# Causal attention: score products in four quarters of the array, two halves per bank, the clip on GpSimd, and a new order of work

**Profiler page.** How to read it: one execution, slowest core, us unless ns; L and a number is a source line. 1 busy time by engine, 2 the same in 40 slices (tenths; PEclk the granted TensorE clock), 3 DMA queues, 4 the chain that set the end, 5 groups by cost and what they waited for, 6 DMA issues and landing times.

```text
span 920.7 us, 23158 instructions
## 1 busy us (share of the span) xinstructions
PE 819.5 (89%) x8800; PEld 623.9 (68%) x8800; DVE 709.2 (77%) x1544; ACT 484.9 (53%) x1156; POOL 535.5 (58%) x439
## 2 busy tenths in 40 slices
PE   4788956798976899999999789989999999996996
PEld 1344424577764787878877568867778787774885
DVE  3689763477756988888888578788888888884894
ACT  3434320355644666666666444356666666653541
POOL 3376662145325777777777443467677776773441
PEclk9999985555556999999999889999999999997999
DMA  9100000021200000000000000000000000000011
GB/s 285 35 1 0 1 1 0 16 45 36 73 4 1 2 2 2 2 2 2 2 2 2 2 1 1 2 1 2 2 3 2 2 1 3 2 2 1 23 35 34
DMA packets 27835, 14.66 MB, mean 16 GB/s; under 512 B 17792, under 2 KB 25088, under 8 KB 27728
## 3 DMA queue, kind: packets, MB, share of 16 engines
q1 hardware_dynamic: 27056, 12.32, 5.0%
q10 hardware_dynamic: 672, 0.88, 0.3%
HBM read 11.10 MB, written 2.10 MB: 14 GB/s over the span
## 4 chain that ended last, share of the span: by engine, by line
PE 70%; DVE 11%; POOL 9%; ACT 5%; issue 4%; DMA 0%; POOLq 0%; DVEq 0%; ACTq 0%
PE ps L1018 7%; PE ps L1007 7%; PE ps L990 6%; PE ps L1051 6%; PE ps L1066 5%; PE ps L992 5%; PE ps L991 5%; PE ps L1038 4%; PE ps L1333 4%; PE ps L232 3%; PE ps L645 2%; PE ps L1309 2%; PE ps L1029 2%; POOL a_acc L466 2%; PE ps L1310 2%
## 5 line engine op out<-in xcount | busy, mean ns | idle before, releaser
L1241 POOL TENSOR_TENSOR c_rot<-c_rsum,c_inv 128x1024 f32<-128x1024 f32 x64 | 121.9, 1905 | 113.1 <-ACT c_inv L1134 107.8
L1233 POOL TENSOR_TENSOR c_rsum<-c_rcos,c_rsin 128x512 f32<-128x512 f32 x128 | 160.5, 1276 | 20.1 <-DVE c_rsin L1162 19.9
L1161 DVE TENSOR_TENSOR c_rcos<-ps,c_costab 128x512 f32<-128x512 f32 x128 | 87.9, 687 | 8.9 <-ACT c_sq L1086 8.9
L990 PE MATMUL ps<-wqkv_hi,c_x_hi 128*128 128x512 f32 x192 | 83.8, 436 | 11.7 <-DVE c_x_lo L1182 11.3
L1162 DVE TENSOR_TENSOR c_rsin<-ps,c_sintab 128x512 f32<-128x512 f32 x128 | 87.2, 681 | 0.0
L1148 DVE TENSOR_REDUCE c_ssum<-c_prob 128x8 f32<-128x512 f32 x64 | 43.9, 686 | 51.8 <-ACT c_prob L1126 51.8
L1097 ACT ACTIVATE c_x_hi<-ps 128x128 fp32r<-128x128 f32 x64 | 17.7, 277 | 118.0 <-PE ps L1030 118.0
L1190 DVE TENSOR_REDUCE c_ss<-c_sq 128x16 f32<-128x1024 f32 x64 | 77.4, 1209 | 0.0
L992 PE MATMUL ps<-wqkv_hi,c_x_lo 128*128 128x512 f32 x192 | 77.4, 403 | 0.0
L1018 PE MATMUL ps<-lwo,c_oT 128*128 128x128 f32 x512 | 75.8, 292 | 1.6 <-ACT c_oT L1118 1.6
L991 PE MATMUL ps<-wqkv_lo,c_x_hi 128*128 128x512 f32 x192 | 77.1, 401 | 0.0
(11 more groups left out here) (182 smaller groups left out, 2014.2 us busy)
## 6 DMA issues: line engine op xcount, KB each, us to landing
b_ctxT<-in_ctxT SPq DMA_DIRECT2D x8, 256.0 KB, 2.9
ctxpad<-in_ctx SPq DMA_DIRECT2D x32, 64.0 KB, 2.6
out<-Y SPq DMA_DIRECT2D x8, 256.0 KB, 2.3
wqkv<-in_wqkv SPq DMA_DIRECT2D x2, 768.0 KB, 7.8
w<-in_w SPq DMA_DIRECT2D x2, 341.0 KB, 5.5
X<-in_x SPq DMA_DIRECT2D x2, 256.0 KB, 5.5
X<-in_x SPq DMA_DIRECT2D x1, 512.0 KB, 8.7
lwo<-in_lwo SPq DMA_DIRECT2D x2, 256.0 KB, 6.1
```

What stands on the lines that cost most here:

```text
L990: pe.matmul(out, x_hi[:, g % 2, :], w_hi[:, cols], start=True, stop=False)
L1161: dve.tensor_tensor(rcos[:, heads], qk[:, heads], costab[:, heads], ALU.mult).then_inc(s_rcos, 1)
L1233: pool.tensor_tensor(rsum[:, heads], rcos[:, heads], rsin[:, heads], ALU.add).then_inc(s_rsum, 1)
L1241: pool.tensor_tensor(rot[:], rsum[:], inv[:].unsqueeze(2).broadcast_to([P, 2 * LH, LHD]), ALU.mult).then_inc(s_rot, 1)
```

**Timings so far.**

- median of 3 runs: 924.81 us
- profiled execution: 922.83 us
- its span: 920.7 us
- mean granted TensorE clock: 0.891
- PE busy: 819.5 us (89%)
- PE weight load busy: 623.9 us (68%)
- VectorE busy: 709.2 us (77%)
- GpSimd busy: 535.5 us (58%)
- ScalarE busy: 484.9 us (53%)

**Reference program.**

```python
h = shift_token(x)                      # second half of the features comes from the token before
q, k, v = split(h @ wqkv)               # 8 heads of 64
q = l2norm(q) * qs; k = l2norm(k) * ksc # l2norm clips the norm at 1e-12
q, k = rotary_xpos(q, k)
sim = (8 * q) @ k.T                     # per head and sequence, 64 x 64
sim = where(i < j, -max, sim)
o = softmax(sim) @ v
x = x + o @ wo
```

**Change tried.** The changed parts, in the order of the diff:

- The score products. A pair of 64x64 matmuls per head and sequence used rows e and output partitions e, for both sequences. Now sequence 1 writes the other output partitions (`at = e ^ s`), so that the four products of two heads use four different quarters of the array. The same exchange is made where the probabilities are read.
- PSUM. Each of the two R banks now holds the scores of one sequence in its first 256 columns and the outputs of the same sequence in its last 256. The output projection and the turned input share the bank that held the outputs of sequence 1. The causal mask, written by one matmul of 512 columns, is now written by two of 256.
- The clip of the sum of squares was a VectorE reduction over pairs of the sum and a floor; it is now one GpSimd operation on 128x16. It, the logarithm, the inverse root and the scaling of q and k move to the next step of the pipeline.
- The order. TensorE: q and k projections, output projection, v projection, scores, turning of the input, of the probabilities, of q and k, product with v. VectorE: first half of the rotary products, residual, second half, maximum, subtraction, low part of the input, sum of squares, sum of the exponentials and its reciprocal (this pair one step earlier than before). ScalarE and GpSimd are ordered to match; the second half of the turned q and k is copied in the next step.

Long runs of removed lines, which stand in the functions above, are left out of the diff.

```diff
--- before.py
+++ after.py
...
     rsum, rot = sb("c_rsum", [P, 2 * LH, LHD]), sb("c_rot", [P, 2 * LH, LHD])
-    ss, ssc, lss, inv = (sb("c_ss", [P, 2 * LH, 2]), *(sb(f"c_{n}", [P, 2 * LH]) for n in ("ssc", "lss", "inv")))
+    ss, ssc, lss, inv = (sb(f"c_{n}", [P, 2 * LH]) for n in ("ss", "ssc", "lss", "inv"))
     v = sb("c_v", [P, 4, INNER])
...
     smax, ssum, sinv = (sb(f"c_{n}", [P, LH]) for n in ("smax", "ssum", "sinv"))
@@ -946,10 +946,12 @@
...
+    HALVES = LH // 2 * SEQ
+    ps_score = ps["R"][:, :, 0:HALVES]
+    ps_o = ps["R"][:, :, HALVES:2 * HALVES]
+    ps_y, ps_xT = ps["O"][:, 0:D], ps["O"][:, D:2 * D]
+
+    s_tab = sem("c_tables_ready")
     s_xturned, s_xhi, s_xlo = (sem(f"c_{n}") for n in ("x_turned", "x_hi_ready", "x_lo_ready"))
...
                                                          "rsin_ready"))
@@ -963,13 +965,27 @@
...
     def tensor(pe):
+        def project(layer, i, n):
+            g = i - 1
+            G = layer * N + g
+            w_hi, w_lo = t["wqkv_hi"][layer], t["wqkv_lo"][layer]
+            if n < 2:
+                wait(pe, s_rcos, 2 * (G - 1) + n + 1)
+                wait(pe, s_rsin, 2 * (G - 1) + n + 1)
+                out = ps_qk[:, n * INNER:(n + 1) * INNER]
+            else:
+                wait(pe, s_v, G)
+                wait(pe, s_pT, layer * N + max(g - 3, 0))
+                out = ps_v
+            cols = slice(n * INNER, (n + 1) * INNER)
+            pe.matmul(out, x_hi[:, g % 2, :], w_hi[:, cols], start=True, stop=False)
+            pe.matmul(out, x_hi[:, g % 2, :], w_lo[:, cols], start=False, stop=False)
+            pe.matmul(out, x_lo[:, g % 2, :], w_hi[:, cols], start=False, stop=True).then_inc(s_qkv, 1)
+
         def step(layer, i):
...
+                if i == 1:
                     pe.wait_ge(t["s_split"], t["split"]["wqkv", layer])
...
                         pe.wait_ge(m["floor"], GROUPS)
@@ -978,18 +994,20 @@
...
+                pe.wait_ge(s_xlo, base + i)
+                project(layer, i, 0)
+                project(layer, i, 1)
+            if live(i, 5, N):
+                g = i - 5
+                G = base + g
+                pe.wait_ge(s_oT, 2 * (G + 1))
+                pe.wait_ge(s_xlo, base + min(i, N))
+                wait(pe, s_res, G)
+                for x in range(LH // 2):
+                    mm = pe.matmul(ps_y, oT[:, x, :], t["lwo"][layer][:, x, :], start=(x == 0), stop=(x == LH // 2 - 1))
+                mm.then_inc(s_y, 1)
+            if live(i, 1, N):
+                project(layer, i, 2)
             if live(i, 3, N):
...
                 G = base + g
@@ -997,26 +1015,22 @@
...
                     pe.wait_ge(f["gelu"], len(HCH) * GROUPS)
+                    pe.wait_ge(f["res"], GROUPS)
                 wait(pe, s_sub, G)
+                wait(pe, s_oT, 2 * (base + max(g - 1, 0)))
                 pe.wait_ge(s_qkT, 2 * (G + 1))
-                pe.matmul(ps_score, t["ident16"][:], t["causal16"][:], start=True, stop=False,
-                          skip_group_check=True)
+                for s in range(2):
+                    pe.matmul(ps_score[:, s, :], t["ident16"][:], t["causal16"][:, 0:LH // 2, :], start=True,
+                              stop=False, skip_group_check=True)
                 for x in range(LH // 2):
...
                         for e in range(2):
-                            mm = pe.matmul(ps_score[e * SEQ:(e + 1) * SEQ, x * P + s * SEQ:x * P + (s + 1) * SEQ],
+                            at = e ^ s
+                            mm = pe.matmul(ps_score[at * SEQ:(at + 1) * SEQ, s, x * SEQ:(x + 1) * SEQ],
                                            qkT[e * LHD:(e + 1) * LHD, x, s * SEQ:(s + 1) * SEQ],
...
                     if i == 0:
@@ -1025,7 +1039,7 @@
...
                 wait(pe, s_xlo, base + i)
-                wait(pe, s_oT, 2 * (base + max(i - 4, 0)))
+                wait(pe, s_res, base + max(i - 4, 0))
                 pe.matmul(ps_xT[0:D // 2, :], Y[:, i, 0:D // 2], c("ident"), start=True, stop=True)
...
                           stop=True).then_inc(s_xturned, 1)
@@ -1046,31 +1060,42 @@
...
+                for n in range(2):
+                    wait(pe, s_qkT, 2 * (G - 1) + n + 1)
+                    for x in range(LH // 2):
+                        y = n * LH // 2 + x
+                        mm = pe.transpose(ps_qkT[n][:, x * P:(x + 1) * P],
+                                          rot[:, 2 * y:2 * y + 2, :].rearrange("p s k -> p (s k)"), c("ident"))
+                    mm.then_inc(s_rturned, 1)
             if live(i, 4, N):
...
                 G = base + g
-                if g == 0 and layer == 1:
-                    pe.wait_ge(f["res"], GROUPS)
                 pe.wait_ge(s_pT, G + 1)
-                wait(pe, s_res, G)
-                pe.wait_ge(s_xlo, base + min(i + 1, N))
+                pe.wait_ge(s_sub, base + min(i - 2, N))
                 for x in range(LH // 2):
-                    for s, bank in ((0, ps_o0), (1, ps_o1)):
+                    for s in range(2):
                         for e in range(2):
-                            mm = pe.matmul(bank[e * LHD:(e + 1) * LHD, x * SEQ:(x + 1) * SEQ],
+                            at = e ^ s
+                            mm = pe.matmul(ps_o[e * LHD:(e + 1) * LHD, s, x * SEQ:(x + 1) * SEQ],
                                            v[s * SEQ:(s + 1) * SEQ, g % 4, (2 * x + e) * LHD:(2 * x + e + 1) * LHD],
-                                           pT[s * SEQ:(s + 1) * SEQ, x * P + e * SEQ:x * P + (e + 1) * SEQ],
-                                           start=True, stop=True)
+                                           pT[s * SEQ:(s + 1) * SEQ, x * P + at * SEQ:x * P + (at + 1) * SEQ],
+                                           start=True, stop=True, skip_group_check=True)
                 mm.then_inc(s_av, 1)
...
     def scalar(act):
+        def square(G, n):
+            wait(act, s_ss, G)
+            act.wait_ge(s_qkv, 3 * G + n + 1)
+            act.activation(sq[:, n * LH:(n + 1) * LH, :].rearrange("p h d -> p (h d)"),
+                           ps_qk[:, n * INNER:(n + 1) * INNER], ACT.Square).then_inc(s_sq, 1)
+
+        def rot_turned(G, n):
+            wait(act, s_sc, G)
+            act.wait_ge(s_rturned, 2 * G + n + 1)
+            act.activation(qkT[:, 4 * n:4 * n + 4, :].rearrange("p x t -> p (x t)"), ps_qkT[n],
+                           ACT.Copy).then_inc(s_qkT, 1)
+
         def step(layer, i):
...
             if i == 0:
@@ -1078,16 +1103,20 @@
...
             if live(i, 1, N):
+                square(base + i - 1, 0)
+            if live(i, 3, N):
+                rot_turned(base + i - 3, 1)
+            if live(i, 2, N):
+                G = base + i - 2
+                act.wait_ge(s_ssc, G + 1)
+                act.activation(lss[:], ssc[:], ACT.Ln).then_inc(s_lss, 1)
+                act.wait_ge(s_lss, G + 1)
+                wait(act, s_rot, G)
+                act.activation(inv[:], lss[:], ACT.Exp, scale=-0.5).then_inc(s_inv, 1)
+            if live(i, 1, N):
                 g = i - 1
...
+                square(G, 1)
                 act.wait_ge(s_qkv, 3 * (G + 1))
...
                 act.activation(v[:, g % 4, :], ps_v, ACT.Copy).then_inc(s_v, 1)
@@ -1096,101 +1125,79 @@
...
             if live(i, 4, N):
...
+                G = base + i - 4
                 act.wait_ge(s_pturned, G + 1)
...
+                rot_turned(base + i - 2, 0)
             if live(i, 3, N):
...
+            if live(i, 4, N):
+                G = base + i - 4
+                act.wait_ge(s_av, G + 1)
+                wait(act, s_y, G)
+                for s in range(2):
+                    act.activation(oT[:, :, s * SEQ:(s + 1) * SEQ], ps_o[:, s, :].rearrange("p (x t) -> p x t", t=SEQ),
+                                   ACT.Copy).then_inc(s_oT, 1)
         return step
...
     def vector(dve):
-        flat = ps_score.rearrange("p (h k) -> p h k", k=SEQ)
+        by_seq = lambda a: a.rearrange("p (x s) k -> p s x k", s=2)
+        logits = ps_score.rearrange("p s (x k) -> p s x k", k=SEQ)
+        largest = smax[:].rearrange("p (s x) -> p s x", s=2)
         qk = ps_qk.rearrange("p (h d) -> p h d", d=LHD)
...
 
+        def rotary(G, n):
+            heads = slice(n * LH, (n + 1) * LH)
+            wait(dve, s_rsum, 2 * (G - 1) + n + 1)
+            dve.wait_ge(s_sq, 2 * G + n + 1)
+            dve.tensor_tensor(rcos[:, heads], qk[:, heads], costab[:, heads], ALU.mult).then_inc(s_rcos, 1)
+            dve.tensor_tensor(rsin[:, heads].rearrange("p h (u d) -> p h u d", u=2), halves[:, heads, ::-1, :],
+                              sintab[:, heads].rearrange("p h (u d) -> p h u d", u=2),
+                              ALU.mult).then_inc(s_rsin, 1)
+
         def step(layer, i):
             base = layer * N
-            if live(i, 4, N):
...
+            if live(i, 1, N):
+                if i == 1:
+                    dve.wait_ge(s_tab, 6 * (layer + 1))
```

(77 more changed lines are left out.)

**After the run.** The kernel now needs 3.9% less time.

The changed kernel takes 890.08 us (median of 4 runs, 888.02 to 892.77), against 926.26 us of the kernel before in the same comparison: a ratio of 0.9614, 95% interval 0.957 to 0.9658, so 36 us faster. That is under the low end of the predicted range, 893 us. The profiled execution's span is 886.1 us (920.7 before).

A forecast was written before the change was run, and what follows sets the result against it. TensorE was taken to bound the causal steps: 0.46 us saved on scores less 0.05 for the mask, about 0.41 a step, times 64 tiles is 26 us, less 2 for fill and drain: 24 us, to 901 us, range 893 to 914.

The forecast's parts named there:

- With the scores in four quarters a step should lose 0.46 us: Score products on TensorE: 32 instructions, 1.15 us in two quarters, were to cost 0.69 us in four, like the product with v.
- less 0.05 for the mask: Causal mask on TensorE: writing it in two halves adds one instruction and perhaps 0.05 us a step.
- the forecast 0.41 us: Causal step on TensorE: net saving expected on the path, 0.46 us from the scores less 0.05 us for the mask.
- 64 tiles give 64 x 0.41 = 26 us: Whole launch: the saving of about 0.41 us a step, counted for all 64 tiles, gives 26 us.
- less 2 us for fill and drain: Fill and drain of each layer, where TensorE waits for others: they keep some 2 us, leaving 24 us.
- In the causal steps TensorE sets the pace.: Causal steps before the change: TensorE works almost without a gap through the 7.22 us step, with VectorE next.
- VectorE's 0.76 us wait for the exponentials: VectorE before the change: waits 7.6 us in ten steps, so its own work fills about 6.5 of 7.22 us.
- The new ring from the q projection to the product with v fits in the step.: Q projection, square, rotary products, maximum, subtraction, product with v: about 6.1 to 6.6 us, fitting with little to spare.
- the forecast 6.8 us: Causal step after the change: expected length, 7.22 us less about 0.41 us.
- the estimate of 6.1 to 6.6: Length in us, put together from durations, of the new chain from q projection to product with v.
- The clip and the slack on GpSimd are off the path.: VectorE loses the 0.19 us clip, needing about 6.3 us; GpSimd and inverse root gain a whole step of slack, off the path.

**Why the change made it faster, and why the prediction was short.**

The prediction was 901 us, between 893 and 914; measured were 890.08 us.

The main cause of the 36 us: a causal step fell from 7.22 to 6.54 us. Of this, 0.41 us a step and 21.5 us of the launch come from the score products in four quarters of the array (with two quarters put back in the changed kernel: 6.95 us a step, 911.63 us). Another 12 us come from the rest of the change, which is the order and the banks (that kernel against the kernel before, 923.63 us in that comparison: ratio 0.986, 0.9827 to 0.9893). The two make 33.5 us and not 36, since the kernel before took 926.26 us in the one comparison and 923.63 in the other. The amounts hold in this order: the quarters are worth 0.41 us a step once the new order is there, and what follows says that relief of TensorE in the old order was worth nothing.

- *"With the scores in four quarters a step should lose 0.46 us", less 0.05 for the mask.* The price of the quarters is right: the 32 instructions take 0.63 us from start to next start instead of 1.08. That the step lost the forecast 0.41 us by them is in part luck, as two small things cancel: the mask in two halves costs the same 0.32 us as in one, so that term is nothing, and the subtraction, which the product with v waits for in the changed kernel, kept about 0.05 us back.
- *"64 tiles give 64 x 0.41 = 26 us", less 2 us for fill and drain.* A little too high. The same 0.41 us brought 21.5 us, which is 21.5 / 0.41 = 52 full steps' worth and not 59. The traces before and after have 27 steps of nearly the full length in each of the two layers, 54 in all; the others belong to the fill.
- *The prediction gave the new order no term of its own on TensorE.* This is the step that failed: it put the new order at nothing, and the 12 us that it is worth carried the time below the range. The runs showed two things in its place, a cheaper place for the output projection and a ring over the other engines, which the next point tells. The sum priced each operation at its old duration in whatever place it came to stand. In the old order the output projection stood between the scores (64x64 matmuls) and the turning of the input (128x64), and took 1.09 us; between the k and the v projection it takes 0.81, of which the projections give back 0.08. In the kernel before, with only that move made, it took 0.89 us in front of the scores, and cut in two it took 0.44 us in front of them and 0.64 behind. So about 0.2 us is paid for the one more change of the array's shape, and not by the matmul. In the cut kernel the first weight load starts 0.23 us ahead of its matmul behind the v projection, and only together with it behind the scores. The Trainium skill, page "TensorEngine Tiling (Array Packing)", section Tiling Modes, says that changing the tiling mode, and not just the tile, drains TensorE; the 0.2 us in these traces agree with that.
- *"In the causal steps TensorE sets the pace."* Not so in the kernel before, and this is the more important lesson. TensorE was busy for 49.98 of 50 us, and yet a ring over other engines, a chain of waits that comes back to its start one step later, closed at the same 7.2 us: product with v, output copy, exponentials, their sum at the head of VectorE's step, then VectorE's whole list to the low part of the input, for which the next product with v waited. With half of the score products left out of the old kernel, 0.5 us a step less for TensorE, the time stayed at 924.28 us (ratio 1.001, 0.9985 to 1.0035). With the output projection moved alone, 0.2 us a step, it stayed at 925.18 us. With half of the score products left out and ScalarE's exponentials put ahead of its output copy it fell to 905.63 us. So relief of TensorE of this size, without the order, brought nothing at all. The trace before had this written in it: VectorE's 0.76 us wait for the exponentials in every step, which the prediction read as spare time. It was one link of the ring. And the product with v started 0.15 us behind the low part of the input for 56 of 64 tiles, the same distance as where the profile names that wait.
- *The new ring from the q projection to the product with v fits in the step.* It fits in the forecast 6.8 us, and at 6.54 it lies inside the estimate of 6.1 to 6.6. But it does not lie under TensorE's time: it closes at the new step itself. The q projection's square makes VectorE wait 0.38 us in each step; from there VectorE works without a gap to the subtraction, and the product with v starts 0.15 us behind its end for 57 of 64 tiles. With two quarters put back it starts 0.30 us behind it, and 0.05 us sooner after the turning of q and k. This ring is read from the traces; no run moved a link of it. The changed order breaks the old ring, since the sum of the exponentials now stands behind the subtraction in VectorE's step and the product with v no longer waits for the low part of the input of the next tile.
- *The clip and the slack on GpSimd are off the path.* Right. With the clip back on VectorE the changed kernel takes 888.42 us, the same as with it on GpSimd; VectorE's wait for the square took it up.

The 12 us can't be split into two amounts that would each be had alone. By the durations the step went from 7.22 to 6.95 us with two quarters, 0.20 us of it by the cheaper place of the output projection and the other 0.07 by the broken ring, about what TensorE's own list was shorter than the ring. The cheaper place gave nothing by itself, and breaking the ring alone, with TensorE's list as it was, was not run. What the quarters alone would give in the old order and with its banks was not run either; the halved scores, a relief as large, gave nothing there. In both kernels the two row groups of the array that make the scores of one sequence write the same bank, at different partitions. With four quarters and the old banks both sequences would write the same partitions of that bank from different row groups; the new halves of the banks give each sequence a bank of its own. What that is worth is not shown. The Trainium skill, page "TensorEngine Tiling (Array Packing)", section Restrictions and Gotchas, says that different row tiles cannot access the same PSUM bank at the same time; no run here shows it.

**What to carry to other kernels.**

A busy share of 100% does not say that an engine is the only pace. Before an engine is relieved, follow a wait that recurs in every step, such as VectorE's 0.76 us here, round to itself: if the ring is as long as the step, the relief brings nothing until a link of it is moved. Leaving out some of the engine's work is the cheapest test of it. Look at the distances too. In a steady pipeline every distance repeats, but one that is as short as where the profile names the wait, 0.15 us here, says that the operation waits, though the profile may count none; one that is longer, as the 0.30 us with two quarters, says that it does not. The changed kernel has such a ring again, through the square and the subtraction, about 0.05 us a step longer than TensorE's own list (estimated from the distances), so relieving TensorE further would likely bring little. And count the changes between array shapes in TensorE's list: the output projection put beside other full-array work made one change fewer, and that saved TensorE some 0.2 us here.

**What the runs showed of the hardware.**

- 32 instructions of 64x64 on a moving 64 columns took 1.08 us in two quarters and 0.63 in four, both at a granted clock of 1.00: 1.7 times as fast and not twice, from 34 ns down to 20 ns each.
- The same eight instructions of the output projection took 1.09 us between two other array shapes, and 0.81 to 0.89 us where their neighbours on both sides had the full shape too. Behind full-array work their first weight load started 0.23 us ahead of its matmul, behind the 64x64 products together with it.
- The two matmuls of 256 columns for the mask took the same 0.32 us as the one of 512.
- The product with v started 0.15 us behind the end of the VectorE operation that it waited for, for 56 of 64 tiles in the kernel before and 57 in the changed one, also where the profile counted TensorE as busy up to its start.
